# Rope tables and B/C rows of a state-space scan laid out in halves instead of interleaved pairs

## The chip, the cores and the metric

The kernel runs on one core of one Trainium2 chip. The metric is the device time of one execution in microseconds (us); lower is better. Most executions of this kernel agree within a few tenths of a per cent.

## The reference, cut to what matters

The program is four layers in a row (a state-space mixer, a mixture-of-experts FFN, a linear attention, a dequantized FFN). The change touches the first one alone. There, 2 batches of 2048 tokens go through 64 heads with a state of 8 x 64 each:

```
zxbcdt = x @ W_in                          # z, xs, Braw (64), Craw (64), dt_raw (64 heads)
dt  = softplus(dt_raw + dt_bias)
Bh  = rms(Braw) + B_bias[head]             # the same 64 rows for all heads, a bias for each head
Ch  = rms(Craw) + C_bias[head]
phi = cumsum(dt) * rope_freqs[head]        # 32 angles for each head and token
rope: r1 = v[0::2]*cos(phi) - v[1::2]*sin(phi)     # pairs (even row, odd row)
      r2 = v[0::2]*sin(phi) + v[1::2]*cos(phi)
h   = exp(-exp(A_log)*dt) * h + u outer Bh         # scan over tokens
y   = h . Ch                                       # over the 64 rows of the state
```

The 64 state rows are summed over in both products, so their order is free as long as B, C, the biases and the signs keep the same one.

## The kernel before, in words

`project_and_decay` (lines 105 to 385) does the projections in 16 steps, one for each chunk of 128 tokens of both batches, and stores its results in scratch tensors in DRAM. Its SP queue (`store`, L180 to L210) writes the normalized B and C rows (`bcn`, 64 rows of B and 64 of C on the partitions) with six DMAs in each step: every row is written twice for two heads side by side, and a second time with even and odd rows swapped, 512 KB in all. Then it writes the decay pieces, their negatives, phi, et, u and wu.

`state_space_scan` (lines 388 to 980) follows. It has 64 steps: 16 chunks c, and in each of them 4 groups k of 16 heads. A step number below is t = 4c + k. Its instructions stand written out one after the other, without a loop. In step t:

- DVE makes eight rounds of four products each (`products`, L923 to L939): bias added to the C or B rows, which lie in PSUM, times a cosine or a sine table (`cs`, `sn`). It also makes eight masks (`p_M`, L943), the outputs of the step before (L960, L964), and near its end the new state (`p_SR`, L953), which waits for PE's `ns` product (L733).
- POOL adds the products up (`p_CR` L606, `p_BR` L610), reduces angles of later steps (`turns`, L597) and spreads u (`stage_u`, L589).
- PE makes scores, exponents, transposes and outputs; ACT makes exponentials, copies from PSUM, and the sines and cosines of step t + 2 (`sines`, L811 and L814). For each new chunk ACT copies the B and C rows to PSUM (`held_bc`, L780).
- SP issues every transfer, in program order. A wait of SP holds back all that stands behind it.

The tables: ACT makes cosines and sines in narrow tiles `c4`, `s4` (named p_tr_c and p_tr_s in the trace), 32 frequency rows for each of 4 heads on 128 partitions. DVE wants them as `cs`, `sn`, each row for both members of its pair. SP's `expand` (L493 to L503) makes that copy from SBUF to SBUF with 8 DMAs of 256 KB in each step: 64 partitions of the narrow tile go to every second partition of the wide one. Step t of SP sends the tables of step t + 1, once ACT has made them and DVE is through with the buffer's last use. DVE's first product of a step waits for all 8 (L928), and so does POOL's next write to the narrow sine tile (L596).

The order of SP in step t is: `load_phi(t+3)`, `load_g(t+1)` (two small loads GR, two of 12 rows GL), `load_last` (store of y, load of et), `expand(t+1)`, `load_u(t+1)`, in steps with k = 1 `load_bc(c+1)` (one DMA of 512 KB), and `load_wu(t+1)`, which waits for PE's `ns` product.

Of the kernel before, what the change touches and what calls it, by code (L numbers as in the profile page):

```python
# [22 lines left out]
NB = 4  # L23
# [79 lines left out]
def project_and_decay(nc, held, I, W):  # L103

    with ExitStack() as ctx:
# [54 lines left out]
        ph_ps = ps("ph_ps")  # L160
        xs_ps = [ps(f"xs_ps{b}") for b in range(BATCH)]
        et_ps = [ps(f"et_ps{b}") for b in range(2)]
        NST = 12

        block = ctx.enter_context(nc.Block())

        @block.sync
        def _(e):
            for dst, src in ((w_bc, I["w_bc"]), (w_dt, I["w_dt"]), (w_xs, I["w_xs"])):
                e.dma_start(dst[:, :, :], src.rearrange("(k p) n -> p k n", p=P)).then_inc(S["const_in"], 16)  # L170
            e.dma_start(bias[:, :], on_all_partitions(I["dt_bias"])).then_inc(S["const_in"], 16)
            e.dma_start(nA_bc[:, :], on_all_partitions(I["A_log"])).then_inc(S["const_in"], 16)
            e.dma_start(nA_hm[:, :], I["A_hm"]).then_inc(S["const_in"], 16)
            e.dma_start(triu[:, :], I["c_triu"]).then_inc(S["const_in"], 16)
            e.dma_start(tril[:, :], I["c_tril"]).then_inc(S["const_in"], 16)
            e.dma_start(blk[:, :], I["c_blk"]).then_inc(S["const_in"], 16)
            e.dma_start(sel[:, :, :], I["c_sel"]).then_inc(S["const_in"], 16)

            def load(t, p):
                at_least(e, S["xs_mm"], t, 2, -2)  # L180
                for b in range(BATCH):
                    e.dma_start(xT[:, p, :, b, :],
                                I["xT"].rearrange("(k p) (b c l) -> p k b c l", p=P, b=BATCH, l=L)[:, :, b, bass.ds(t, 1), :]
                                .rearrange("p k c l -> p k (c l)")).then_inc(x_in[p], 16)

            def store(t, p):
                c = bass.ds(t, 1)
                def out(dst, src):
                    e.dma_start(dst, src).then_inc(stored[p], 16)
                at_least(e, S["bcn_ok"], t, 1, 1)  # L190

                bcd = W["bc"][c, :, :, :, :].rearrange("c h r n t -> (c r) h n t")
                for n in range(2):
                    rows = bcn[NS * n:NS * n + NS, p, :]
                    out(bcd[:, :, 2 * n, :], repeat(rows, 2))
                    for m in range(2):
                        out(bcd[m:NS:2, :, 2 * n + 1, :], repeat(rows[1 - m:NS:2, :], 2))
                at_least(e, S["neg_ok"], t, 1, 1, S["prep"])
                out(W["pieces"][c, :, :, :].rearrange("c a r t -> (c r) a t"), pieces[:, p, :, :])
                out(W["negs"][c, :, :, :].rearrange("c a r t -> (c r) a t"), negs[:, p, :, :])  # L200
                at_least(e, S["phi_ok"], t, 2, 2)
                out(W["phi"][c, :, :].rearrange("c r t -> (c r) t"), phi[:, p, :])

                at_least(e, S["et_ok"], t, 2, 2)
                out(W["et"].rearrange("(k c) r t -> c r k t", k=NB)[c, :, :, :].rearrange("c r k t -> (c r) k t"),
                    zero[:, :, :] if isinstance(t, int) and t == 0 else et[:, p, :, :])
                at_least(e, S["u_ok"], t, 2, 2)
                out(W["u"][c, :, :, :].rearrange("c b l d -> (c l) b d"), u[:, p, :, :])
                at_least(e, S["wu_ok"], t, 2, 2)
                out(W["wu"][c, :, :, :].rearrange("c b l d -> (c l) b d"), wu[:, p, :, :])  # L210

            e.wait_ge(S["prep"], 8)
            load(0, 0)
            load(1, 1)

            def step(t, p, more=True):
                store(t, p)
                if more:
                    load(t + 2, p)
            step(0, 0)  # L220
            step(1, 1)
            with e.Fori(1, NC // 2 - 1) as j:
                step(j * 2, 0)
                step(j * 2 + 1, 1)
            step(NC - 2, 0, False)
            step(NC - 1, 1, False)
            for p in range(2):
                e.wait_ge(stored[p], 16 * NST * NC // 2)
# [160 lines left out]
def state_space_scan(nc, held, I, W):  # L389
# [5 lines left out]
    with ExitStack() as ctx:  # L395
# [70 lines left out]
        def _(e):  # L466
# [11 lines left out]

            def load_bc(c):
                at_least(e, S["bcp_ok"], c, 4, 0)  # L480
                e.dma_start(bc[:, :, :], W["bc"][c, :, :, :, :].rearrange("h r n t -> (h r) n t")).then_inc(S["bc_in"], 16)

            def load_phi(t, k, c):
                p = k % 2
# [8 lines left out]
            def expand(t, k):  # L493
                p = k % 2
                used, ready = count(e, t, 2 * NG, -2 * NG), count(e, t, 2, 2)
                if not (isinstance(t, int) and t < 2):
                    e.wait_ge(S["prodC"], used)
                    e.wait_ge(S["prodB"], used)
                for done, wide, narrow in (("cos_ok", cs, c4), ("sin_ok", sn, s4)):
                    e.wait_ge(S[done], ready)  # L500
                    for v in range(2):
                        for m in range(2):
                            e.dma_start(wide[m:P:2, p, v, :, :], narrow[64 * v:64 * v + 64, p, :, :]).then_inc(trig_in[p], 16)  # L503

            def load_g(t, k, c):
                p = k % 2
                if t >= 2:
                    e.wait_ge(S["x_mm"], place["D", t - 2, U - 1] + 1)
                for half in range(2):
                    r = 32 * half  # L510
                    e.dma_start(GR[r:r + 3, p, :, :], W["pieces"][c].rearrange("a (h k q) t -> a h k (q t)", h=4, k=NB)[:, half:4:2, k, :]
                                ).then_inc(g_in[p], 16)
                    e.dma_start(GL[r + 3:r + 15, p, :],
                                W["negs"][c].rearrange("a r t -> (a r) t").rearrange("(z k q) t -> z k (q t)", k=NB, q=NQ)[:, k, :]
                                ).then_inc(g_in[p], 16)

            def load_u(t, k, c):
                p = k % 2
# [19 lines left out]
            def step(t, k, c):  # L538
                final = isinstance(c, int) and c == NC - 1
                if not (final and k):  # L540
                    load_phi(t + 3, (k + 3) % NB, c + (k + 3) // NB)
                if not (final and k == NB - 1):
                    load_g(t + 1, (k + 1) % NB, c + (k + 1) // NB)
                load_last(t, k, c)
                if not (final and k == NB - 1):
                    expand(t + 1, (k + 1) % NB)
                    load_u(t + 1, (k + 1) % NB, c + (k + 1) // NB)
                if k == 1 and not final:
                    load_bc(c + 1)
                if t + 1 < LAST:  # L550
                    load_wu(t + 1, (k + 1) % NB, c + (k + 1) // NB)

# [22 lines left out]
        def _(e):  # L575
# [16 lines left out]

            def turns(s, p, u):
                if u == 0 and not (isinstance(s, int) and s < 2):
                    at_least(e, trig_in[p], s - p, 64, 0)
                at_least(e, S["mg_ok"], s, 3 * NQ, 3 * u + 3)  # L596
                e.tensor_tensor(s4[:, p, u, :], xt[:, u, :], mg[:, u, :], ALU.subtract).then_inc(S["rn_ok"], 1)  # L597

# [32 lines left out]
        def _(e):  # L631
# [4 lines left out]
            def exponents(t, p, q):  # L636
# [1 line left out]
                n = 2 * q  # L638
                i = place["D", t, n]
                if n == 0:  # L640
                    at_least(e, g_in[p], t - p, 4 * 8, 4 * 16)
                at_least(e, S["x_ok"], i, 1, 0)
                bank = [x_ps[(i + half) % 2] for half in range(2)]
                for turn in range(2):
# [131 lines left out]
        def _(e):  # L776
# [2 lines left out]

            def held_bc(c):  # L780

                at_least(e, S["bc_in"], c, 16, 16)
                for bank, rows, free in ((c_ps, 2, "prodC"), (b_ps, 0, "prodB")):
                    at_least(e, S[free], c, 2 * NG * NB, 0)
                    e.activation(bank[:, 0:CT], bc[:, rows, :], ACT.Copy).then_inc(S["bcp_ok"], 1)
# [122 lines left out]
        def _(e):  # L908
# [13 lines left out]
            def products(t, k, c, g):  # L922
                p = k % 2  # L923
                if g == 0:
                    at_least(e, trig_in[p], t - p, 64, 128)
                if k == 0 and g == 0:
                    at_least(e, S["bcp_ok"], c, 4, 2)
                at_least(e, S["rotC"], t, NG, g - 1)  # L928
# [1496 lines left out]
def build(nc, I, out):  # L2425
    def scratch(name, shape, dt=F32):
        return nc.dram_tensor("scratch_" + name, shape, dt, kind="Internal").ap()
    W = {"bc": scratch("bc", (NC, 2, NS, 4, CT)), "phi": scratch("phi", (NC, NH, CT)),
         "pieces": scratch("pieces", (NC, 3, NH, CT), BF16), "negs": scratch("negs", (NC, 3, NH, CT), BF16),
         "et": scratch("et", (NB * NC, P, CT)),  # L2430
         "u": scratch("u", (NC, BATCH, L, DI)), "wu": scratch("wu", (NC, BATCH, L, DI)),
# [29 lines left out]
def laid_out(x):  # L2461
# [4 lines left out]
    A["xT"] = np.ascontiguousarray(x["L0_attn_x"].reshape(TOK, DM).T)  # L2466
    w = x["L0_attn_W_in"]
    o = 2 * DI
    A["w_bc"] = np.concatenate([w[:, o:o + NS], w[:, o + NS:o + 2 * NS]], axis=1)
    A["w_dt"] = w[:, o + 2 * NS:]  # L2470
    A["w_xs"] = w[:, DI:2 * DI]
    A["w_z"] = w[:, :DI]
# [20 lines left out]
    A["c_cols"], A["c_rows"] = cols, rows  # L2493
    A["c_eye"] = np.concatenate([np.eye(P, dtype=f).reshape(2, 64, P).transpose(1, 0, 2)] * 2)
    A["c_low64"] = np.concatenate([np.where(np.arange(64)[:, None] > np.arange(64), f(-1e30), f(0))] * 2).astype(f)
    A["c_sign"] = np.where(r % 2 == 0, f(-1), f(1)).astype(f).reshape(P, 1)
    fr = x["L0_attn_rope_freqs"]

    freq = np.zeros((NB, P, NQ), f)
# [4 lines left out]
    for n, b in enumerate((x["L0_attn_B_bias"], x["L0_attn_C_bias"])):  # L2504
        for h in range(NH):
            k, g, half = h // HB, h % HB // 2, h % 2
            for m in range(2):
                beta[k, half * NS + m:half * NS + NS:2, 2 * n, g] = b[h, m::2]
                beta[k, half * NS + m:half * NS + NS:2, 2 * n + 1, g] = b[h, 1 - m::2]
    A["beta"] = beta  # L2510
    A["x"] = x["L0_attn_x"]
    A["w_out"] = x["L0_attn_W_out"]
# [51 lines left out]
```

## Time and profile before

| | us |
|---|---|
| median of 3 runs | 2913.74 (2901.74 to 2921.51) |
| the profiled execution | 2921.51 |
| its span | 2919.6 |
| busy in the span: PE, DVE, ACT, POOL | 2257.0, 1951.0, 1542.5, 1455.9 |
| DMA queue of SP (q1), share of 16 engines | 41.9% |

The span runs from the first to the last instruction of the program; about 2 us of the execution lie around it. Projections take the first 256 us, the scan the next 1350 or so, and the other layers the rest. Granted clock is given as a share of full speed, 2.4 GHz; 0.5 is 1.2 GHz.

### The profile page before, as it was taken

What the parts mean: (1) busy time and instruction counts of PE and PEld (TensorE: products, weight loads), DVE (VectorE), ACT (ScalarE), POOL (GpSimd) and SP (SyncE); (2) the same over time, 40 slices, a digit from 0 to 9 for tenths busy, and PEclk for the clock granted to TensorE, in tenths of its full rate; (3) what the DMA queues carried; (4) which work ended last, traced back from release to release, by engine and by line L of the source; (5) the groups of instructions that cost most, each with busy time, mean ns of one, the idle gap of its engine ahead of it and who ended that gap; (6) DMA issues with size and microseconds to landing.
All of it is one profiled execution on the core that took longest, in us unless ns stands there. A gap on an engine that the chain in (4) does not pass through costs nothing. (4 is left out here: it accounts for less than half of the span.)

```text
span 2919.6 us, 62599 instructions
## 1 busy us (share of the span) xinstructions
PE 2257.0 (77%) x19953; PEld 1645.7 (56%) x19954; DVE 1951.0 (67%) x5279; ACT 1542.5 (53%) x3098; POOL 1455.9 (50%) x2255
## 2 busy tenths in 40 slices
PE   7883788887888887887886488878588857768887
PEld 4552555555555555555555377756344435547887
DVE  3442999999999999999998133346422227766676
ACT  3445888889888888888883011135211112222222
POOL 1222877777777877877776000024211124433454
PEclk7775888999989899998987699988799979888898
DMA  4666656666666666666663733234222223321111
GB/s 135 179 183 169 172 156 171 163 173 159 165 164 163 172 160 170 167 168 165 159 170 97 227 98 97 86 116 144 91 69 70 69 67 112 121 85 48 43 43 37
DMA packets 292652, 379.63 MB, mean 130 GB/s; under 512 B 44644, under 2 KB 230310, under 8 KB 291942
## 3 DMA queue, kind: packets, MB, share of 16 engines
q1 hardware_dynamic: 275862, 337.17, 41.9%
q0 software_dynamic: 9872, 27.28, 2.8%
q10 hardware_dynamic: 6688, 12.23, 1.3%
q8 instruction: 131, 2.15, 0.3%
q14 instruction: 99, 0.81, 0.1%
HBM read 151.03 MB, written 91.29 MB: 83 GB/s over the span
## 5 line engine op out<-in xcount | busy, mean ns | idle before, releaser
L606 POOL TENSOR_TENSOR p_CR<-p_pc 128x256 f32<-128x256 f32 x512 | 373.5, 729 | 240.8 <-DVE p_pc L930 199.2
L687 PE MATMUL p_ps_sc<-p_CR,p_BR 64*128 64x128 f32 x4096 | 339.5, 311 | 77.4 <-DVE p_M L943 53.2
L610 POOL TENSOR_TENSOR p_BR<-p_pb 128x256 f32<-128x256 f32 x512 | 373.2, 729 | 27.1
L820 ACT ACTIVATE p_D<-p_ps_x 128x512 f32<-128x512 f32 x512 | 289.4, 592 | 153.0 <-PE p_ps_x L653 152.3
L687 PEld LDWEIGHTS p_ps_sc<-p_CR,p_BR 64*128 64x128 f32 x4096 | 288.7, 212 | 139.8 <-issue 112.3
L943 DVE TENSOR_TENSOR p_M<-p_ps_sc,p_D 128x512 f32<-128x512 f32 x512 | 328.3, 681 | 15.6 <-PE p_ps_sc L687 12.3
L930 DVE SCALAR_TENSOR_TENSOR p_pc<-p_ps_c,p_beta,p_cs 128x256 f32<-128x256 f32 x512 | 243.0, 475 | 40.4 <-DMA p_sn<-p_tr_s 20.8
L702 PE MATMUL p_ps_y<-p_M,p_uexp 128*32 128x128 f32 x4096 | 265.1, 278 | 3.2 <-ACT p_D L820 2.7
L930 DVE SCALAR_TENSOR_TENSOR p_pc<-p_ps_c,p_beta,p_sn 128x256 f32<-128x256 f32 x512 | 242.7, 474 | 0.0
L936 DVE SCALAR_TENSOR_TENSOR p_pb<-p_ps_b,p_beta,p_cs 128x256 f32<-128x256 f32 x512 | 242.7, 474 | 0.0
L936 DVE SCALAR_TENSOR_TENSOR p_pb<-p_ps_b,p_beta,p_sn 128x256 f32<-128x256 f32 x512 | 242.6, 474 | 0.0
L702 PEld LDWEIGHTS p_ps_y<-p_M,p_uexp 128*32 128x32 f32 x4096 | 212.2, 111 | 37.8 <-issue 28.4
L665 PE MATMUL p_ps_x<-p_ident,p_BR 128*128 128x128 f32 x960 | 155.9, 287 | 85.4 <-ACT p_D L820 78.3
L695 PE MATMUL p_ps_y<-p_CR,p_ST 128*32 128x128 f32 x2048 | 213.6, 287 | 0.0
L647 PE MATMUL p_ps_x<-p_low,p_eye 64*128 64x256 bf16 x1024 | 117.7, 313 | 118.4 <-ACT p_BT L826 90.4
L597 POOL TENSOR_TENSOR p_tr_s<-p_xt,p_mg 128x256 f32<-128x256 f32 x256 | 186.3, 728 | 30.0 <-ACT p_mg L801 22.8
L665 PEld LDWEIGHTS p_ps_x<-p_ident,p_BR 128*128 128x128 f32 x960 | 106.7, 145 | 124.8 <-POOL p_BR L610 63.5
L1700 POOL DMA_DIRECT2D scratch_ro<-p_o x72 | 39.0, 542 | 254.3 <-DVE p_o L1807 254.3
L1730 PE MATMUL p_ps_up<-k_w,p_xT 128*128 x288 | 128.7, 570 | 44.2 <-issue 43.6
L1801 DVE TENSOR_TENSOR p_h<-p_sa,p_ps_up 128x224 f32<-128x224 f32 x72 | 27.9, 388 | 189.8 <-ACT p_sa L1777 189.8
L2315 ACT ACTIVATE p_sg<-p_ps_g,k_gs 128x256 f32<-128x256 f32 x128 | 53.7, 471 | 188.8 <-PE p_ps_g L2252 188.8
L2195 POOL TENSOR_TENSOR p_hl<-p_h,p_hh 128x512 fp32r<-128x512 f32 x64 | 88.7, 1385 | 116.9 <-DVE p_hh L2378 116.9
(276 smaller groups left out, 5487.5 us busy)
## 6 DMA issues: line engine op xcount, KB each, us to landing
p_cs<-p_tr_c SPq DMA_DIRECT2D x256, 256.0 KB, 4.0
p_sn<-p_tr_s SPq DMA_DIRECT2D x256, 256.0 KB, 4.4
p_phib<-scratch_phi SPq DMA_DIRECT2D x256, 128.0 KB, 3.1
p_x<-scratch_rt SPq DMA_DIRECT2D x72, 128.0 KB, 2.0
scratch_ro<-p_o POOLq DMA_DIRECT2D x72, 128.0 KB, 2.0
p_xT<-in_xT SPq DMA_DIRECT2D x64, 128.0 KB, 3.0
scratch_u<-p_u SPq DMA_DIRECT2D x16, 512.0 KB, 3.9
scratch_wu<-p_wu SPq DMA_DIRECT2D x16, 512.0 KB, 5.1
```

The lines of the kernel that those rows point to most:

```text
L597: e.tensor_tensor(s4[:, p, u, :], xt[:, u, :], mg[:, u, :], ALU.subtract).then_inc(S["rn_ok"], 1)
L606: e.tensor_tensor(CR[:, p, g, :], pc[:, g % 2, 0, :], pc[:, g % 2, 1, :], ALU.add).then_inc(S["rotC"], 1)
L610: e.tensor_tensor(BR[:, p, g, :], pb[:, g % 2, 0, :], pb[:, g % 2, 1, :], ALU.add).then_inc(S["rotB"], 1)
L665: m = e.transpose(x_ps[i % 2][:, (g * 2 + b) * P:(g * 2 + b + 1) * P], BR[:, t % 2, 2 * q + g, b * L:(b + 1) * L], ident[:, :])
L687: m = e.matmul(sc_ps[half][:, (g * 2 + b) * L:(g * 2 + b + 1) * L], BR[half * 64:half * 64 + 64, p, 2 * q + g, b * L:(b + 1) * L], CR[half ...
L695: m = e.matmul(yx_ps[32 * q:32 * q + 32, b * L:(b + 1) * L], ST[:, k, g, b, 32 * q:32 * q + 32], CR[:, k % 2, 2 * q + g, b * L:(b + 1) * L ...
L702: m = e.matmul(yi_ps[32 * q:32 * q + 32, b * L:(b + 1) * L], uexp[:, p, b, 4 * q + h, :], M[:, m_slot(p, 2 * q + h % 2), (h // 2 * 2 + b) ...
L820: e.activation(D[:, n, :], x_ps[i % 2][:, :], ACT.Exp).then_inc(S["x_ok"], 1)
L930: e.scalar_tensor_tensor(out=pc[:, g % 2, n - 2, :], in0=c_ps[:, (n - 2) * CT:(n - 1) * CT], scalar=beta[:, k, n, g:g + 1], in1=tr[:, p, g ...
L936: e.scalar_tensor_tensor(out=pb[:, g % 2, n, :], in0=b_ps[:, n * CT:(n + 1) * CT], scalar=beta[:, k, n, g:g + 1], in1=tr[:, p, g % 2, g // ...
L943: e.tensor_tensor(M[:, m_slot(p, n), :], sc_ps[n % 2][:, :], D[:, n, :], ALU.mult).then_inc(S["m_ok"], 1)
L1730: m = e.matmul(up_ps[p][:, 0:2 * HID], xT[:, p, k, :], w13[:, k, bass.ds(x, 1), :].rearrange("p e n -> p (e n)"), start=(k == 0), stop=(k ...
```

## The change: rows in halves, smaller DMAs, another order on SP

The 64 rows of B and of C are ordered even rows first, then odd rows (by permuting columns of the weight, the sign and the biases on the host). The scratch tensor `bc` keeps 192 rows, some twice, and is written by four DMAs (192 KB) instead of six (512 KB); reading it takes eight DMAs of 64 KB instead of one of 512 KB. A table's copy goes to contiguous blocks of 32 partitions, with 16 DMAs of 128 KB for each step instead of 8 of 256 KB. The GL load is cut from one DMA of 12 rows to three of 4 rows, twice a step. On SP `load_u` stands ahead of `load_last`, and `load_bc` stands in steps with k = 2, ahead of `expand`, instead of in steps with k = 1 behind it. All counts that wait for these DMAs follow.

```diff
-        NST = 12
+        NST = 10
...
-                bcd = W["bc"][c, :, :, :, :].rearrange("c h r n t -> (c r) h n t")
-                for n in range(2):
-                    rows = bcn[NS * n:NS * n + NS, p, :]
-                    out(bcd[:, :, 2 * n, :], repeat(rows, 2))
-                    for m in range(2):
-                        out(bcd[m:NS:2, :, 2 * n + 1, :], repeat(rows[1 - m:NS:2, :], 2))
+                bcd = W["bc"][c, :, :].rearrange("c r t -> (c r) t")
+                out(bcd[0:64, :], bcn[0:64, p, :])
+                out(bcd[64:96, :], bcn[0:32, p, :])
+                out(bcd[96:160, :], bcn[64:128, p, :])
+                out(bcd[160:192, :], bcn[64:96, p, :])
...
-                e.dma_start(bc[:, :, :], W["bc"][c, :, :, :, :].rearrange("h r n t -> (h r) n t")).then_inc(S["bc_in"], 16)
+                for n, row in ((2, 96), (3, 128), (0, 0), (1, 32)):
+                    for h in range(2):
+                        e.dma_start(bc[h * 64:(h + 1) * 64, n, :],
+                                    W["bc"][bass.ds(c, 1), row:row + 64, :].rearrange("c r t -> (c r) t")).then_inc(S["bc_in"], 16)
...
-                    for v in range(2):
+                    for h in range(4):
                         for m in range(2):
-                            e.dma_start(wide[m:P:2, p, v, :, :], narrow[64 * v:64 * v + 64, p, :, :]).then_inc(trig_in[p], 16)
+                            r = h % 2 * 64 + m * 32
+                            e.dma_start(wide[r:r + 32, p, h // 2, :, :], narrow[h * 32:h * 32 + 32, p, :, :]).then_inc(trig_in[p], 16)
...
-                    e.dma_start(GL[r + 3:r + 15, p, :],
-                                W["negs"][c].rearrange("a r t -> (a r) t").rearrange("(z k q) t -> z k (q t)", k=NB, q=NQ)[:, k, :]
-                                ).then_inc(g_in[p], 16)
+                    for a in range(3):
+                        e.dma_start(GL[r + 3 + 4 * a:r + 7 + 4 * a, p, :],
+                                    W["negs"][c, a].rearrange("(h k q) t -> h k (q t)", h=4, k=NB)[:, k, :]).then_inc(g_in[p], 16)
...
                     load_g(t + 1, (k + 1) % NB, c + (k + 1) // NB)
+                    load_u(t + 1, (k + 1) % NB, c + (k + 1) // NB)
                 load_last(t, k, c)
+                if k == 2 and not final:
+                    load_bc(c + 1)
                 if not (final and k == NB - 1):
                     expand(t + 1, (k + 1) % NB)
-                    load_u(t + 1, (k + 1) % NB, c + (k + 1) // NB)
-                if k == 1 and not final:
-                    load_bc(c + 1)
...
-                    at_least(e, trig_in[p], t - p, 64, 128)
+                    at_least(e, trig_in[p], t - p, 128, 256)
...
-    A["c_sign"] = np.where(r % 2 == 0, f(-1), f(1)).astype(f).reshape(P, 1)
+    A["c_sign"] = np.where(r % NS < NS // 2, f(-1), f(1)).astype(f).reshape(P, 1)
```

The instructions of SP in a scan step with k = 1, from the end of `load_g` on, before the change (each name is the tile written and the tile or tensor read):

```order
L513 DMA p_GL<-scratch_negs 12x1024
L477 DMA scratch_y<-p_y 128x256
L536 DMA p_et<-scratch_et 128x256
L503 DMA p_cs<-p_tr_c 64x1024 x4
L503 DMA p_sn<-p_tr_s 64x1024 x4
L520 DMA p_u_in<-scratch_u 128x2x128
L481 DMA p_bc<-scratch_bc 128x1024
L526 DMA p_wu<-scratch_wu 128x2x128
```

The same stretch of SP in a step with k = 1 after the change:

```order
L517 DMA p_GL<-scratch_negs 4x1024 x3
L523 DMA p_u_in<-scratch_u 128x2x128
L476 DMA scratch_y<-p_y 128x256
L539 DMA p_et<-scratch_et 128x256
L506 DMA p_cs<-p_tr_c 32x1024 x8
L506 DMA p_sn<-p_tr_s 32x1024 x8
L529 DMA p_wu<-scratch_wu 128x2x128
```

The load of u moved ahead of the tables, the load of bc left this step, and each table's copy has eight DMAs instead of four.

The stretch of SP in a step with k = 2, from the end of `load_g` on, before the change:

```order
L513 DMA p_GL<-scratch_negs 12x1024
L477 DMA scratch_y<-p_y 128x256
L536 DMA p_et<-scratch_et 128x256
L503 DMA p_cs<-p_tr_c 64x1024 x4
L503 DMA p_sn<-p_tr_s 64x1024 x4
L520 DMA p_u_in<-scratch_u 128x2x128
L526 DMA p_wu<-scratch_wu 128x2x128
```

The same stretch of SP in a step with k = 2 after the change:

```order
L517 DMA p_GL<-scratch_negs 4x1024 x3
L523 DMA p_u_in<-scratch_u 128x2x128
L476 DMA scratch_y<-p_y 128x256
L539 DMA p_et<-scratch_et 128x256
L482 DMA p_bc<-scratch_bc 64x256 x8
L506 DMA p_cs<-p_tr_c 32x1024 x8
L506 DMA p_sn<-p_tr_s 32x1024 x8
L529 DMA p_wu<-scratch_wu 128x2x128
```

Here the eight loads of bc now stand ahead of the tables of the step that follows.

## Rows read from the trace of the kernel before

**Rows 1.** The page: DVE's busy tenths and PE's granted clock in 40 slices.
```profile
DVE  3442999999999999999998133346422227766676
...
PEclk7775888999989899998987699988799979888898
```

**Rows 2.** Windows, steps 25 to 28: stretch, its length, busy us, clock, DMA share, GB/s.
```profile
797.07:817.21 20.14, 16.69 (x221) 11.59 (x216) 18.94 (x45) 17.47 (x33) 16.23 (x29) 0.85 0.68 180
817.21:838.92 21.71, 18.12 (x232) 12.42 (x231) 19.23 (x45) 17.83 (x35) 16.13 (x28) 0.82 0.57 150
838.92:861.01 22.09, 18.57 (x255) 12.63 (x253) 19.13 (x45) 18.97 (x39) 16.12 (x28) 0.85 0.59 154
861.01:879.91 18.90, 14.61 (x216) 10.20 (x216) 18.86 (x45) 17.88 (x36) 16.08 (x28) 1.00 0.69 173
```

**Rows 3.** Waits of DVE in the scan, 300 to 1560 us.
```profile
DVE p_SR L953 <- issue: 55.8, 35, 2.1
DVE p_pc L930 <- issue: 17.4, 15, 1.5
```

**Rows 4.** Timeline of DVE in step 27, its instructions with idle time before them.
```profile
838.13 0.87 DVE L953 SCALAR_TENSOR_TENSOR p_SR<-p_SR,p_et,p_ps_ns 128x256 f32<-128x256 f32 x2 [1.71 <-issue]
...
859.26 0.87 DVE L953 SCALAR_TENSOR_TENSOR p_SR<-p_SR,p_et,p_ps_ns 128x256 f32<-128x256 f32 x2 [1.71 <-issue]
...
861.01 0.48 DVE L930 SCALAR_TENSOR_TENSOR p_pc<-p_ps_c,p_beta,p_cs 128x256 f32<-128x256 f32 x1 [0.88 <-issue]
```

**Rows 5.** Timeline of the SP queue in step 26 (k = 2): start, us taken, DMA.
```profile
819.56 0.43 SPq L513 DMA_DIRECT2D p_GL<-scratch_negs  x1
...
821.83 0.42 SPq L536 DMA_DIRECT2D p_et<-scratch_et  x1
824.60 3.17 SPq L503 DMA_DIRECT2D p_cs<-p_tr_c  x4
827.82 4.46 SPq L503 DMA_DIRECT2D p_sn<-p_tr_s  x4
832.32 0.69 SPq L520 DMA_DIRECT2D p_u_in<-scratch_u  x1
```

**Rows 6.** Timeline of SP and POOL in step 25: tables sent, and landed.
```profile
803.28 3.17 SPq L503 DMA_DIRECT2D p_cs<-p_tr_c  x4
...
815.21 0.73 POOL L597 TENSOR_TENSOR p_tr_s<-p_xt,p_mg 128x256 f32<-128x256 f32 x1 [0.34 <-DMA p_sn<-p_tr_s]
```

**Rows 7.** Tile view: issue ns min/median/max of a DMA; landing, p_sn, then p_cs.
```profile
L503 SPq DMA_DIRECT2D p_sn<-p_tr_s x256: 596/1158/1542, 278.1 to 1567.2; - x128
DMA to landing us min/median/max: 3.9/4.4/5.8
...
DMA to landing us min/median/max: 3.0/4.0/5.1
...
L513 SPq DMA_DIRECT2D p_GL<-scratch_negs x128: 387/432/502, 266.5 to 1553.7; - x128
...
L489 SPq DMA_DIRECT2D p_phib<-scratch_phi x256: 311/432/2057, 259.7 to 1511.9; - x128
...
L189 SPq DMA_DIRECT2D scratch_bc<-p_bcn x96: 599/604/712, 22.3 to 246.3; - x96
```

**Rows 8.** Timeline of PE in step 27: the same four matmuls twice.
```profile
841.16 0.39 PE L647 MATMUL p_ps_x<-p_low,p_eye 64*128 64x256 bf16 x4
...
853.07 0.61 PE L647 MATMUL p_ps_x<-p_low,p_eye 64*128 64x256 bf16 x4 [1.10 <-ACT p_BT L826]
```

**Rows 9.** Timeline of SP and ACT at the scan's start.
```profile
265.15 0.35 SPq L481 DMA_DIRECT2D p_bc<-scratch_bc  x1
...
269.69 0.37 ACT L785 ACTIVATE p_ps_c<-p_bc 128x256 f32<-128x256 f32 x1
```

**Rows 10.** Timeline of POOL and SP in the last projection step.
```profile
245.83 1.63 POOL L241 TENSOR_TENSOR p_negs<-p_none,p_pieces 64x768 bf16<-64x768 bf16 x1 [12.31 <-DVE p_pieces L375]
...
247.54 0.60 SPq L189 DMA_DIRECT2D scratch_pieces<-p_pieces  x1
```

More of the change, by code:

```diff
@@ L594, in turns @@
                 if u == 0 and not (isinstance(s, int) and s < 2):
-                    at_least(e, trig_in[p], s - p, 64, 0)
+                    at_least(e, trig_in[p], s - p, 128, 0)
                 at_least(e, S["mg_ok"], s, 3 * NQ, 3 * u + 3)
@@ L640, in exponents @@
                 if n == 0:
-                    at_least(e, g_in[p], t - p, 4 * 8, 4 * 16)
+                    at_least(e, g_in[p], t - p, 8 * 8, 16 * 8)
                 at_least(e, S["x_ok"], i, 1, 0)
@@ L780, in held_bc @@
             def held_bc(c):
-                at_least(e, S["bc_in"], c, 16, 16)
+                at_least(e, S["bc_in"], c, 128, 128)
                 for bank, rows, free in ((c_ps, 2, "prodC"), (b_ps, 0, "prodB")):
@@ L2427, in scratch @@
         return nc.dram_tensor("scratch_" + name, shape, dt, kind="Internal").ap()
-    W = {"bc": scratch("bc", (NC, 2, NS, 4, CT)), "phi": scratch("phi", (NC, NH, CT)),
+    W = {"bc": scratch("bc", (NC, 192, CT)), "phi": scratch("phi", (NC, NH, CT)),
          "pieces": scratch("pieces", (NC, 3, NH, CT), BF16), "negs": scratch("negs", (NC, 3, NH, CT), BF16),
@@ L2468, in laid_out @@
     o = 2 * DI
-    A["w_bc"] = np.concatenate([w[:, o:o + NS], w[:, o + NS:o + 2 * NS]], axis=1)
+    A["w_bc"] = np.concatenate([w[:, o:o + NS:2], w[:, o + 1:o + NS:2], w[:, o + NS:o + 2 * NS:2], w[:, o + NS + 1:o + 2 * NS:2]], axis=1)
     A["w_dt"] = w[:, o + 2 * NS:]
@@ L2507, in laid_out @@
             for m in range(2):
-                beta[k, half * NS + m:half * NS + NS:2, 2 * n, g] = b[h, m::2]
-                beta[k, half * NS + m:half * NS + NS:2, 2 * n + 1, g] = b[h, 1 - m::2]
+                beta[k, half * NS + m * 32:half * NS + m * 32 + 32, 2 * n, g] = b[h, m::2]
+                beta[k, half * NS + m * 32:half * NS + m * 32 + 32, 2 * n + 1, g] = b[h, 1 - m::2]
     A["beta"] = beta
```

## The prediction

> **What bounds the kernel now.** I read the page first, then the busy time by stretches, the waits, and last the timelines of single queues. The busy tenths show that only one long part is near its limit on one engine: DVE stands at 9 from about 260 to 1600 us, the scan [rows 1]. The stretches of four scan steps in a row (25 to 28, cut at DVE's first product) show that DVE has 18.9 to 19.2 us of work in each, while the steps last 20.14, 21.71, 22.09 and 18.90 us [rows 2]. The last of the four has no idle time, and there PE has its full clock; the others idle 1.2, 2.5 and 3.0 us at a clock of 0.82 to 0.85. So the scan is bound by DVE, with a slack of 6.7 us in four steps that PE and ACT cause. DVE's idle time stands mainly before the new state, 55.8 us in 35 waits, and before the first product of a chunk, 17.4 us in 15 [rows 3]; both kinds are seen in step 27, 1.71 and 0.88 us [rows 4]. DMA engines are busy 57 to 69% of such a step [rows 2]: no limit as an average, but a transfer can come late.
>
> The transfer that matters is the copy of the tables. The reader should see how near it already is. In step 25 SP sends the first table at 803.28, and POOL's write to the sine tile is released by the landing of the last at 815.21 [rows 6]; step 26 needs it at 817.21 [rows 2]. That copy takes 11.9 us with 2.0 us to spare. In step 26 the issues run from 824.60 to 832.28 [rows 5]; the last began some 1.2 us before that end (1158 ns is the median) and lands 4.4 us after its start [rows 7], at 835.5. Step 27 starts at 838.92 [rows 2], so 3.4 us are to spare there. DVE itself never waits for tables in the steady scan; SP waits for ACT's cosines instead, from 822.25 to 824.60, 2.35 us [rows 5].
>
> **Projections.** Two stores fewer in each of 16 steps, and 320 KB less. SP's cost per store is 0.60 us [rows 7], so SP gains 1.3 us a step, but it waits for other engines there. In the last step the pieces go out at 247.54, just after POOL finished their negatives at 247.46 (245.83 + 1.63) [rows 10]: the six stores of bc are hidden behind that. The gain is 0, and at most 1.3 us where the last stores land sooner.
>
> **Work ahead of the tables.** Four GL loads more cost 0.43 us each with 0.05 between issues [rows 5, 7], 1.9 us. The load of u, now ahead of the tables, adds 0.45 (it took 0.69 behind the full queue, where it stood [rows 5]). Together 2.35 us, which is just SP's wait for the cosines in step 26: covered there, in part uncovered where the wait is shorter. In steps with k = 2 eight loads of bc come on top. No row shows such a load (DRAM to 64 partitions, 64 KB). The nearest is the load of phi to 32 partitions, 0.43 us; the store of bc from 32 or 64 partitions takes 0.60 [rows 7]. With 0.05 between them this makes 3.85 us, at most 5.2; I take 3.85, since phi is a load too. SP would reach the tables at 822.25 + 2.35 + 3.85 = 828.45 instead of 824.60.
>
> What is queued behind the tables is the load of wu. SP was through at 833.0 (832.32 + 0.69) and had 5.9 us left in the step [rows 2, 5]; with the longer copy (below) it ends near 838.7, as step 27 starts, so the next step's loads lose almost nothing. The moved load of u waits for POOL's last use of that buffer, in the step before; if POOL were late, the tables would now wait behind it, but the old place comes only some 8 us later and no row of DVE's waits points to it.
>
> **The copy itself.** The bytes are the same, the DMAs twice as many and half as big. Before, most issues of p_sn were held up by the queue (0.60 is the lowest, 1.16 the median) [rows 7], so 256 KB went each 1.2 us: it was paced by the DMA engines. Sixteen issues at 0.60 us plus 0.04 take 10.2 us: now SP sets the pace. I take 0.60 because both nearest forms with a part of SBUF's partitions as source, the lowest p_sn issue and bc's stores from 64 and 32 partitions, take it [rows 7]. The last issue then starts 9.6 us in and, with an emptier queue, lands 3.0 us later, the lowest landing of p_cs [rows 7]: 12.6 us instead of 10.9, or 1.7 us longer. If an issue takes 0.43 us as phi's, the engines keep the pace and the copy stays at 10.9. If the queue fills as before behind slow issues, 4.4 us replace 3.0 and it takes 14.0.
>
> The trace shows that the copy runs at 256 KB in about 1.2 us, some 215 GB/s [rows 7]. The Trainium skill (SBUF — State Buffer, section "Door 1: The DMA port swizzle") says that partitions 0 to 63 reach only 8 of the 16 DMA ports, no more than 0 to 31 do, with a ceiling near 218 GB/s. By that rule, the old source, 64 partitions of one half, was already held to that rate, as the trace agrees. The new destination loses half its ports too; by an estimate from the page 2.1 MB would still take 9.6 us if reads and writes have ports of their own, and my sum would stand.
>
> **The sum.** Step 27's tables land at 828.45 + 12.6 = 841.05 and are wanted at 838.92: a stall of 2.1 us. Low end: bc loads at 0.43 and a copy of 10.9 give 839.35, 0.4 us. High end: bc loads at 0.60 and a copy of 14.0 give 843.8, 4.9 us. There are 15 such steps: 32 us, from 6 to 73. Not all of it reaches the end. Step 27 idles 3.0 us today in waits on PE and ACT, which a late start can fill [rows 2, 4]; but PE gets its first operands late as well, and step 28 has no slack. None absorbed and all absorbed bound it; I take half, 16 us. In the other 45 steps or so the copy's 1.7 us meet 2.0 us to spare, as in step 25, with SP's start later here and there. I charge 0.3 us for each on average, 14 us, and half of that, 7. At the scan's start ACT takes bc at 269.69, 4.5 us after its one issue [rows 9]. Eight issues end at 269.0 and land about 2 us later: 1.3 us late, and with the longer copy 3 us before DVE starts. Sum: 16 + 7 + 3 = +26 us, on the profiled execution's 2921.5 us, 2947.5. The median is 7.8 us below that execution, so against it 2913.7 + 26 = 2940. The time outside the scan stays.
>
> **Rivals.**
>
> *B, the DMA engines keep the pace.* Issues from 32 partitions may cost 0.43 us as phi's loads do [rows 7]. Then only the k = 2 steps lose 0.4 us each and the idle time swallows it: 2914 to 2920. For it: phi's row. Against it: the 0.60 us of bc's stores from 32 rows.
>
> *C, the smaller copies run slower on the engines.* Source and destination of one DMA now lie in 32 neighbouring partitions each. If an issue then needs 0.75 us on average, the copy takes 16 x 0.79 + 3.0 = 15.6 us, 4.7 more. Steps with 2 to 3.4 us to spare then stall by 1.3 to 2.7, the k = 2 steps by 5. That is 45 x 1.8 + 15 x 5 = 156 raw, near 80 with half absorbed and less if PE's waits shrink too; I price it at +60, 2974. For it: the queue was full in all these steps. Against it: the bytes are the same and were held by the source's half before.
>
> *D, faster: PE's slow stretches go.* In step 27 the same four matmuls take 0.39 us and, after a gap of 1.10, 0.61 us [rows 8]; the clock is granted at 0.85 there and 1.00 in step 28 [rows 2]. A step at the full clock lasts 18.9 us. A changed rhythm of table landings moves PE's gaps. If one of the three slow steps of each chunk kept the full clock, 15 x 2.6 = 39 us would go: 2875. It decides from the point where PE's gaps in such a step stay as short as in step 28. For it: 73 us of DVE's idle time hang on it [rows 3]. Against it: the change adds delays and takes no work from PE or ACT.
>
> **How the numbers follow.** The forecast has a chance of 0.50, with +5 to +45 us as its own range; B 0.20, C 0.19, D 0.11. A measurement of this kernel can tell about 1% (29 us) from no change. Of the forecast's half, 0.28 lies within 1% and 0.22 above. B gives 0.17 within and 0.03 faster, C 0.19 slower, D 0.06 faster and 0.05 within. Sums: faster 0.09, same 0.50, slower 0.41. The range goes from 2905, which leaves out the better half of D, to 2985, which takes in C's price but not the ends where nothing is absorbed.
>
> **What would show it.** Right: issues of p_cs and p_sn near 0.60 us; DVE's first product in steps with k = 3 ended by a landing of p_sn, about 15 waits of 2 us; the eight bc loads at 0.43; steps with k = 3 longer than 22.1 us. Wrong: no DVE wait for p_sn (B); such waits in nearly every step (C); a clock near 1.00 and steps near 19 us in a row (D). If waits are there and the time is unchanged, more was absorbed than half.

## The result, and the profile after

The changed kernel takes 2984.44 us in the median of 4 runs (2970.6 to 2996.77), the kernel before 2909.96 us (2901.74 to 2921.51) beside it. The ratio is 1.0246, with a 95% interval of 1.0211 to 1.0280: slower by 2.5%, some 72 us. The forecast was +26 us, with +5 to +45 as its own range. The time lies just inside the wide range of 2905 to 2985 us, whose upper end was set for the price of rival C.

The time lies in the scan. The busy time by stretches of the kernel after, for 13 whole chunks (DVE's first product of step 8 to that of step 60), and then for steps 25 to 28 as in [rows 2] (length, then busy PE, PE's weight loads, DVE, ACT, POOL, clock, DMA share, GB/s):

```profile
448.78:1579.69 1130.91, 872.59 (x11848) 610.66 (x11848) 988.18 (x2289) 933.48 (x1819) 836.45 (x1459) 0.89 0.64 156
814.61:834.97 20.36, 16.84 (x244) 11.96 (x238) 19.04 (x44) 18.18 (x37) 16.02 (x28) 0.92 0.65 159
834.97:860.34 25.37, 19.40 (x280) 13.39 (x280) 18.94 (x45) 22.25 (x42) 16.01 (x28) 0.93 0.62 149
860.34:880.78 20.44, 14.22 (x182) 10.32 (x184) 18.94 (x44) 13.19 (x30) 17.14 (x31) 0.83 0.70 175
880.78:899.89 19.11, 14.46 (x220) 10.04 (x220) 18.95 (x45) 18.09 (x36) 15.00 (x25) 1.00 0.66 155
```

The same 13 chunks of the kernel before:

```profile
450.38:1516.36 1065.98, 868.75 (x11857) 598.26 (x11853) 987.78 (x2289) 936.72 (x1821) 838.12 (x1456) 0.89 0.63 166
```

Every engine has the work it had, and PE the same mean clock, 0.89. A chunk takes 87.0 us (1130.91 / 13) instead of 82.0. Times 15 chunks that is 75 us, all of the loss. Most of it stands in one step of four: step 26 (k = 2) takes 25.37 us instead of 21.71 [rows 2]. Steps differ from chunk to chunk, so here are the means over the 13 chunks, read from the timelines: the length of a step (from DVE's first product to that of the next step), then what the SP queue does in a chunk (issues with the short gaps between them, and waits). Three kernels of the experiments below stand beside the two.

| us | before | changed | bc_one_load | tiny8 | full_tiny8 |
|---|---|---|---|---|---|
| step with k = 0 | 18.9 | 19.9 | 19.4 | 19.0 | 19.5 |
| k = 1 | 20.4 | 20.7 | 20.5 | 20.6 | 20.5 |
| k = 2 | 21.4 | 25.8 | 20.8 | 22.4 | 26.6 |
| k = 3 | 21.3 | 20.7 | 20.7 | 20.1 | 20.6 |
| SP's issues in a chunk | 60.5 | 83.2 | 78.3 | 66.5 | 83.6 |
| SP's waits in a chunk | 21.4 | 3.7 | 3.2 | 15.8 | 3.6 |

In the changed kernel the step with k = 2 is 4.3 us longer and the one behind it gives back 0.6; the steps with k = 0 and 1 add 1.3.

The waits of DVE in the scan (300 to 1560 us) name the cause, against [rows 3]: waits for tables, of which there were none, are now the longest, and the waits before the new state fell from 55.8 to 28.2 us (the view names no releaser for them; by the kernel that instruction waits for PE's `ns` product):

```profile
DVE p_pc L933 <- DMA p_sn<-p_tr_s: 107.7, 31, 8.2
DVE p_SR L956 <- issue: 28.2, 23, 1.7
DVE p_pc L933 <- issue: 13.2, 8, 1.7
```

So DVE waits 108 us for tables, and other waits shrank by 32 us (27.6 before p_SR, 4.2 before p_pc). The rest, 76 us, is the loss.

And this is the timeline of the SP queue through the slow step 26, where [rows 5] had a wait of 2.35 us ahead of the tables:

```profile
833.21 0.59 SPq L529 DMA_DIRECT2D p_wu<-scratch_wu  x1
833.85 1.92 SPq L491 DMA_DIRECT2D p_phib<-scratch_phi  x4
835.80 0.80 SPq L514 DMA_DIRECT2D p_GR<-scratch_pieces  x1
836.65 1.10 SPq L517 DMA_DIRECT2D p_GL<-scratch_negs  x3
837.79 0.77 SPq L514 DMA_DIRECT2D p_GR<-scratch_pieces  x1
838.61 1.10 SPq L517 DMA_DIRECT2D p_GL<-scratch_negs  x3
839.76 0.40 SPq L523 DMA_DIRECT2D p_u_in<-scratch_u  x1
840.26 0.51 SPq L476 DMA_DIRECT2D scratch_y<-p_y  x1
840.82 0.43 SPq L539 DMA_DIRECT2D p_et<-scratch_et  x1
841.29 6.28 SPq L482 DMA_DIRECT2D p_bc<-scratch_bc  x8
847.68 5.00 SPq L506 DMA_DIRECT2D p_cs<-p_tr_c  x8
852.73 5.82 SPq L506 DMA_DIRECT2D p_sn<-p_tr_s  x8
858.59 0.59 SPq L529 DMA_DIRECT2D p_wu<-scratch_wu  x1
```

There is no wait in it, only gaps of about 0.1 us and less. From one load of wu to the next SP issues for 25.38 us (833.21 to 858.59), and the step lasts 25.37. The issue of the last table ends at 858.55, and DVE's first product of step 27 waits for it:

```profile
860.34 0.48 DVE L933 SCALAR_TENSOR_TENSOR p_pc<-p_ps_c,p_beta,p_cs 128x256 f32<-128x256 f32 x1 [6.39 <-DMA p_sn<-p_tr_s]
```

In this step the eight loads of bc took 6.28 us. Over the 15 chunks they took 5.3 us in the mean and 5.0 in the median.

The waits of SP show the same for the whole scan, first of the kernel after, then of the kernel before. SP used to wait 207 us for PE's `ns` product and 108 us for the cosines; it was a queue with time to spare. Now these are 37 and 10 us:

```profile
SPq L529 <- PE p_ps_ns L736: 37.3, 24, 3.2
...
SPq L502 <- ACT p_tr_c L814: 9.9, 10, 3.3
```

```profile
SPq L526 <- PE p_ps_ns L733: 207.1, 58, 5.2
SPq L500 <- ACT p_tr_c L811: 107.6, 59, 6.7
```

The projections moved little. DVE's first product of the scan stands at 277.0 us, 8.9 earlier than before, but kernels below with unchanged projections have it at 274.8 (tiny8) and 288.2 (order_bc8), so no gain is shown there.

### The profile page after: what moved, and what is told of

Read it like the earlier page. It is cut to its first block and busy times, and to the rows that moved or that the text cites. A ratio compares the mean times of both kernels' runs of the same rounds, so it can differ in the third digit from the quotient of the medians.

```text
span 2988.2 us, 63411 instructions
## 1 busy us (share of the span) xinstructions
PE 2247.6 (75%) x19953; PEld 1651.9 (55%) x19954; DVE 1957.2 (65%) x5279; ACT 1539.1 (52%) x3098; POOL 1452.5 (49%) x2255
## 5 line engine op out<-in xcount | busy, mean ns | idle before, releaser
L705 PE MATMUL p_ps_y<-p_M,p_uexp 128*32 128x128 f32 x4096 | 291.5, 296 | 2.9 <-ACT p_D L823 2.5
L705 PEld LDWEIGHTS p_ps_y<-p_M,p_uexp 128*32 128x32 f32 x4096 | 230.2, 119 | 44.2 <-issue 31.9
L698 PE MATMUL p_ps_y<-p_CR,p_ST 128*32 128x128 f32 x2048 | 228.5, 305 | 0.0
```

The source lines that it names most:

```text
L698: m = e.matmul(yx_ps[32 * q:32 * q + 32, b * L:(b + 1) * L], ST[:, k, g, b, 32 * q:32 * q + 32], CR[:, k % 2, 2 * q + g, b * L:(b + 1) * L ...
L705: m = e.matmul(yi_ps[32 * q:32 * q + 32, b * L:(b + 1) * L], uexp[:, p, b, 4 * q + h, :], M[:, m_slot(p, 2 * q + h % 2), (h // 2 * 2 + b) ...
```

## The experiments

Theory 1 after the result: the price is SP's time to issue. The change added issues until SP had hardly a wait left in a step, and then further ones ahead of the tables lengthen the chunk. The rival, theory 2: the transfers themselves are slow, since they are small, lie in one half of the partitions, or put 512 KB ahead of the tables. "Chunk" below is the stretch from step 8 to step 60 divided by 13, as above; "table waits" are DVE's waits for p_sn in the scan.

| kernel | ratio to before (95%) | chunk us | table waits us |
|---|---|---|---|
| before | 1 | 82.0 | none |
| changed | 1.0246 (1.0211 to 1.0280) | 87.0 | 107.7 |
| tables16 | 0.9966 (0.9944 to 0.9988) | 81.4 | 9.6 |
| order_only | 1.0005 (0.9984 to 1.0025) | 81.9 | none |
| bc_one_load | 1.0002 (0.9975 to 1.0029) | 81.3 | 37.5 |
| bc_behind | 1.0134 (1.0091 to 1.0177) | 85.6 | 81.7 |
| full_tiny8 | 1.0263 (1.0236 to 1.0290) | 87.1 | 99.0 |
| order_bc8 | 1.0064 (1.0038 to 1.0091) | 82.3 | 23.8 |
| gl_one | 1.0153 (1.0121 to 1.0185) | 84.4 | 59.0 |
| bc_gl_one | 0.9995 (0.9966 to 1.0023) | 81.3 | 6.4 |
| bc_spread | 1.0134 (1.0107 to 1.0162) | 84.5 | 95.1 |
| tiny8 | 0.9995 (0.9981 to 1.0010) | 82.2 | 17.3 |
| tables16_again | 0.9987 (0.9970 to 1.0003) | 81.1 | 12.8 |

**tables16: only the copy in sixteen DMAs.**

```diff
-                    for v in range(2):
+                    for h in range(4):
                         for m in range(2):
-                            e.dma_start(wide[m:P:2, p, v, :, :], narrow[64 * v:64 * v + 64, p, :, :]).then_inc(trig_in[p], 16)
+                            r = h % 2 * 64
+                            e.dma_start(wide[r + m:r + 64:2, p, h // 2, :, :], narrow[h * 32:h * 32 + 32, p, :, :]).then_inc(trig_in[p], 16)
```

> The kernel before, with the tables' copy in 16 DMAs of 32 partitions instead of 8 of 64, rows still interleaved, all else as before. Theory 1 (SP's issue time is the price): an issue takes 0.60 us, the copy 12.6 us instead of 10.9, SP still has spare time in each step; DVE waits for tables in a few steps only, ratio to before 1.000 to 1.006. Theory 2 (the DMA engines are slower with small copies confined to one half of the partitions): the issues are held up to 1 us and more, the copy takes over 14 us, DVE waits in most steps, ratio 1.015 or more.

The tile view of p_sn in this kernel (issue ns min/median/max, and landing):

```profile
L504 SPq DMA_DIRECT2D p_sn<-p_tr_s x512: 463/597/1675, 274.3 to 1553.6; - x171
...
DMA to landing us min/median/max: 2.5/2.7/3.8
```

An issue takes 0.60 us and lands after 2.7, as the prediction took it (0.60 and 3.0). Sixteen copies cost nothing here: 0.9966, below the expected 1.000 to 1.006, and 0.9987 in tables16_again. Theory 2 falls for copies of this size where SP has room. The gain was not expected.

**order_only: only the new order on SP.** The kernel before, with this edit:

```diff
+                    load_u(t + 1, (k + 1) % NB, c + (k + 1) // NB)
                 load_last(t, k, c)
+                if k == 2 and not final:
+                    load_bc(c + 1)
                 if not (final and k == NB - 1):
                     expand(t + 1, (k + 1) % NB)
-                    load_u(t + 1, (k + 1) % NB, c + (k + 1) // NB)
-                if k == 1 and not final:
-                    load_bc(c + 1)
```

> The kernel before with the new order on SP alone: u's load ahead of the tables, and bc's single load of 512 KB ahead of the tables in steps with k = 2. Theory 1 (issue time): two issues more ahead of the tables, 0.9 us, within SP's wait for the cosines: ratio 0.997 to 1.003. Theory 2 (bytes ahead of the tables in the DMA engines): 512 KB delay the tables by some 2.4 us, against 3.4 us to spare in these steps; together with the moved u it would eat it up and cost 0 to 1 us in 15 steps, and with a slower engine more: 1.000 to 1.006, and DVE waits for p_sn in these steps.

1.0005, and DVE never waits for a table. That ratio fits both theories; what speaks against theory 2 is that no wait for p_sn appears. On this queue 512 KB ahead of the tables do no harm; bc_one_load below tests them on the full one.

**bc_one_load: the changed kernel with bc stored and loaded as before.**

```diff
-                for n, row in ((2, 96), (3, 128), (0, 0), (1, 32)):
-                    for h in range(2):
-                        e.dma_start(bc[h * 64:(h + 1) * 64, n, :], ...)
+                e.dma_start(bc[:, :, :], W["bc"][c, :, :, :, :].rearrange("h r n t -> (h r) n t")).then_inc(S["bc_in"], 16)
```

> The changed kernel, but bc is kept in scratch as before (six stores, 512 KB) and read by one DMA at the new place (k = 2, ahead of the tables). Bytes ahead of the tables are the same, issues are one instead of eight. Theory 1: step k = 2 shrinks from 25.8 us by about 4 to 5 us, most of the loss goes: ratio to before 1.003 to 1.010. Theory 2 (bytes): steps with k = 2 stay near 25 us, ratio 1.018 or more.

1.0002, below what theory 1 gave: all of the loss goes, with the same 512 KB ahead of the tables in one DMA. The stretches of this kernel, steps 24 to 27:

```profile
768.57:788.96 20.39, 15.74 (x242) 11.12 (x240) 18.94 (x45) 19.26 (x38) 16.08 (x28) 1.00 0.65 160
788.96:809.36 20.40, 16.64 (x234) 11.68 (x234) 18.94 (x44) 17.53 (x34) 16.04 (x28) 0.92 0.66 160
809.36:829.79 20.43, 15.94 (x253) 11.46 (x252) 18.94 (x44) 17.89 (x35) 16.03 (x28) 1.00 0.72 190
829.79:848.69 18.90, 13.33 (x205) 9.66 (x203) 18.86 (x45) 17.39 (x36) 16.29 (x29) 1.00 0.69 169
```

DVE still waits 37.5 us for tables, and the chunk is no longer than before: other waits of DVE are shorter by as much (before p_SR 31.0 us instead of 55.8, before p_pc 3.7 instead of 17.4). That much lateness is absorbed whole, though SP has only 3.2 us of waits left in a chunk. What the eight loads add on top is not absorbed.

**bc_behind: the eight loads at their old place.**

```diff
-                if k == 2 and not final:
-                    load_bc(c + 1)
                 if not (final and k == NB - 1):
                     expand(t + 1, (k + 1) % NB)
+                if k == 1 and not final:
+                    load_bc(c + 1)
```

> The changed kernel, with bc's eight loads at the old place (k = 1, behind the tables). Theory 1a (SP's queue is full as a whole): the eight issues of 0.6 us lengthen the step after by as much wherever they stand, ratio 1.015 to 1.025. Theory 1b (only the place ahead of the tables costs, SP has room elsewhere): ratio 1.003 to 1.010, steps with k = 2 near 21 us.

1.0134 lies between the two bounds, just under the lower one of theory 1a; 1a was nearer. The step with k = 2 still takes 24.12 us (834.31 to 858.43): the loads stand behind one step's tables, but still ahead of the next step's. Its chunk is 85.6 us, so 1.4 of the 5.7 us between bc_one_load and the changed kernel come from the place; the other 4.2 stay with the eight issues at the old place too.

**full_tiny8: bc_one_load with eight tiny DMAs in the place of the eight loads.**

```diff
                 if k == 2 and not final:
                     load_bc(c + 1)
+                    for i in range(8):
+                        e.dma_start(spare[0:64, i:i + 1], I["c_sign"][0:64, :]).then_inc(S["spare"], 16)
```

> The kernel bc_one_load (ratio 1.000 to before) with eight DMAs of one float for each of 64 partitions (256 bytes each, into a tile that nobody reads) behind bc's one load, ahead of the tables, in steps with k = 2. Theory 1 (issue time on a full queue): such an issue to 64 partitions takes about 0.6 us as bc's loads do, 5.1 us in a step; steps with k = 2 grow from 20.8 to 25 or 26 us as in the changed kernel, ratio 1.020 to 1.026. Theory 2 (the bytes or small packets of bc's loads): 2 KB are nothing, steps with k = 2 stay near 21 us, ratio 0.998 to 1.004.

This decides between the theories: 2 KB in eight DMAs, added to a kernel at 1.0002, give 1.0263, as much as 512 KB in eight. The timeline of its SP queue in step 26, and the length of that step:

```profile
843.74 0.45 SPq L482 DMA_DIRECT2D p_bc<-scratch_bc  x1
844.23 5.01 SPq L551 DMA_DIRECT2D p_spare<-in_c_sign  x8
849.34 5.00 SPq L505 DMA_DIRECT2D p_cs<-p_tr_c  x8
854.39 5.78 SPq L505 DMA_DIRECT2D p_sn<-p_tr_s  x8
```

```profile
835.61:861.93 26.32, 22.29 (x309) 15.51 (x307) 19.28 (x45) 21.38 (x41) 15.97 (x28) 0.86 0.61 146
```

Theory 2 falls for bc's loads too. Nor did the copies behind them slow down: in the steps with k = 2, DVE's first product starts 12.9 to 13.0 us after the first table's issue in the mean of the changed kernel, of bc_behind, full_tiny8 and gl_one alike.

**order_bc8 and tiny8: the same eight where SP has time to spare.** order_bc8 is order_only with bc read in eight DMAs of 64 KB; tiny8 is the kernel before with the eight tiny DMAs of full_tiny8 ahead of the tables in steps with k = 2. The edit of load_bc in order_bc8:

```diff
-                e.dma_start(bc[:, :, :], W["bc"][c, :, :, :, :].rearrange("h r n t -> (h r) n t")).then_inc(S["bc_in"], 16)
+                for n in (2, 3, 0, 1):
+                    for h in range(2):
+                        e.dma_start(bc[h * 64:(h + 1) * 64, n, :], W["bc"][c, h, :, n, :]).then_inc(S["bc_in"], 16)
```

> The kernel order_only (ratio 1.000) with bc read in eight DMAs of 64 KB instead of one of 512 KB, ahead of the tables in steps with k = 2. SP has some 5 us to spare in such a step. Theory 1: the tables go out 8 x 0.64 - 0.6 = 4.5 us later less SP's wait of 0.6 to 1.6 us for the cosines, the margin of 2.9 us covers all but about 1 us, part of which is absorbed: ratio 1.001 to 1.005; the eight loads cost little where SP's queue is not full. Theory 2 (the loads themselves are slow on the engines): the loss is the same as in the changed kernel, ratio 1.015 or more.

> The kernel before with eight DMAs of one float for each of 64 partitions ahead of the tables in steps with k = 2, where SP's queue has some 5 us to spare. Theory 1: the tables go out 5.1 us later less SP's wait of 1.5 to 2.3 us for the cosines, 3 us against a margin of 3.3 us: ratio 1.000 to 1.005, against 1.026 for the same eight on the full queue. Rival (eight issues cost their 5 us wherever they stand): 1.02 or more.

tiny8 came out at 0.9995 and order_bc8 at 1.0064, a little above its range. SP's queue in step 26 of tiny8:

```profile
815.66 6.34 SPq L548 DMA_DIRECT2D p_spare<-in_c_sign  x8
822.11 3.12 SPq L504 DMA_DIRECT2D p_cs<-p_tr_c  x4
825.27 4.41 SPq L504 DMA_DIRECT2D p_sn<-p_tr_s  x4
829.73 0.72 SPq L521 DMA_DIRECT2D p_u_in<-scratch_u  x1
```

and the lengths of its steps 26 and 27:

```profile
810.57:833.15 22.58, 19.03 (x263) 13.10 (x263) 19.16 (x45) 19.39 (x38) 15.00 (x25) 0.85 0.60 151
833.15:852.24 19.09, 15.00 (x232) 10.59 (x230) 18.94 (x44) 17.18 (x35) 17.16 (x31) 1.00 0.69 184
```

The step with k = 2 grows here as well, from 21.4 to 22.4 us in the mean, and the next one shrinks from 21.3 to 20.1. On the full queue the same eight DMAs take the step with k = 2 from 20.8 us (bc_one_load) to 26.6 (full_tiny8). The difference lies there and not in the step behind it. In the kernel before, the tables land 3.2 us before they are wanted in a step with k = 2 (mean, by the median landing), and SP waits for the cosines ahead of them; in bc_one_load that margin is 0.3 us, since the longer copy and the other added issues have used it up. So the same 5 to 6 us of issues are nearly free where there is a margin (0.9995) and are paid in full where there is none (1.0263).

The step behind a late one gives little back. In the changed kernel DVE's first product of step 28 waits for something else and not for tables:

```profile
880.78 0.48 DVE L933 SCALAR_TENSOR_TENSOR p_pc<-p_ps_c,p_beta,p_cs 128x256 f32<-128x256 f32 x1 [1.47 <-issue]
```

Against the 21.3 us of the kernel before, the step with k = 3 takes 19.9 to 20.7 us in the changed kernel, bc_behind, full_tiny8, gl_one, tiny8 and order_bc8, whether the step ahead of it came 1.0 or 5.1 us longer. It holds 18.9 us of DVE's work, so there is not much more to win back.

Why order_bc8 costs 0.6% more than tiny8 is open. In the two profiled executions (2935.12 and 2917.12 us) a chunk is as long in one as in the other (82.3 and 82.2 us), and 13.4 of the 18.0 us between them lie ahead of the scan's first product (288.2 against 274.8 us), in projections that no edit touched. In the steady scan the eight loads cost some 0.4 us in a chunk (82.3 against 81.9 in order_only).

**gl_one and bc_gl_one: fewer GL loads.** The changed kernel, and bc_one_load, with

```diff
-                    for a in range(3):
-                        e.dma_start(GL[r + 3 + 4 * a:r + 7 + 4 * a, p, :],
-                                    W["negs"][c, a].rearrange("(h k q) t -> h k (q t)", h=4, k=NB)[:, k, :]).then_inc(g_in[p], 16)
+                    e.dma_start(GL[r + 3:r + 15, p, :], ...)
```

> The changed kernel with GL read by one DMA of 12 rows in each half as before (two issues a step instead of six). Theory 1 (SP's queue is full in every step): SP gets back 1.2 us of issues and 0.2 us of gaps in each of 64 steps, mostly seen in the steps with k = 2, where SP sets the length: 2 to 5 us less per chunk, ratio to before 1.008 to 1.018. Theory 1b (only what stands in steps with k = 2 counts): 15 x 1.4 = 21 us less, ratio 1.017. Rival (issues of GL do not matter since DVE or PE set the pace): ratio 1.022 to 1.027.

> The changed kernel with both bc's one load (and six stores) and GL's one load of 12 rows: what is left of the change are rows in halves, the tables' copy in 16 DMAs of 32 neighbouring partitions, and the order on SP. SP then has 1 to 2 us to spare in a step. Theory 1: as fast as tables16, ratio to before 0.995 to 0.999. If neighbouring partitions made the copy slower than interleaved ones (ports), its copies would take longer than the 13.2 us of tables16 and the ratio lie above 1.002.

gl_one gives back 0.9% (1.0153), within theory 1's range, though the GL loads carry only 48 KB a step and no engine waits for them after the start of the scan. Their price is that they stand on SP ahead of the tables. It is not paid in full: with four issues fewer in each step SP's issues fall from 83.2 to 76.8 us in a chunk, and the chunk is 2.6 us shorter, as only the step with k = 2 has its tables late every time. bc_gl_one, 0.9995 (expected 0.995 to 0.999), holds rows in halves, sixteen copies to neighbouring partitions and the new order on SP, and is as fast as before within 0.3%. From the first issue to the last landing its copies take 12.7 us in the mean, as in tables16, where the rows are interleaved. So the layout is shown neither to cost nor to bring anything.

**bc_spread: two, four and two loads in the steps with k = 0, 1, 2.**

```diff
-                if k == 2 and not final:
-                    load_bc(c + 1)
+                if k < 3 and not final:
+                    load_bc(c + 1, ((0,), (1, 2), (3,))[k])
```

> The changed kernel with bc's eight loads spread over the steps with k = 0, 1 and 2 (two, four, two), ahead of the tables in each. The number of SP's issues is unchanged. Theory 1 (each step is as long as the longer of SP's work in it and of the compute chain, and SP can hardly work ahead over steps): steps with k = 1 take 19.4 + 2.6 = 22 us, with k = 0 and k = 2 about 20.7 us, the chunk 84 us instead of 87.0: ratio 1.010 to 1.018. If SP's sum over a chunk alone counted (4 x 19.4 + 5.1 = 82.7 us), 1.003 to 1.009. If the loads' number is the price wherever they stand, 1.022 or more.

1.0134 and 84.5 us per chunk, as theory 1 had it; the steps with k = 0 to 3 take 20.5, 22.7, 21.0 and 20.4 us. Here SP waits only 1.1 us in a chunk, and its issues add up to 83.3 us, not the 82.7 that the expectation reckoned. Spread like this, the sum sets nearly the whole time. With the same sum of 83.2 us but all eight loads in one step the chunk is 87.0 us: the other steps then have waits of SP that the slow one cannot use.

**tables16_again.**

> The kernel tables16 once more, with five rounds, since it came out ahead of the kernel before (0.9966). If that is real the ratio is again 0.995 to 0.999; if it was chance, its interval holds 1.000.

0.9987, and the interval (0.9970 to 1.0003) holds 1, while the first time it did not (0.9944 to 0.9988). A gain of 0.1 to 0.3% stays unsettled. In both traces the chunk is a little shorter, 81.4 and 81.1 us instead of 82.0.

## Why the prediction was wrong in size

The direction, the place (tables late in the step after k = 2) and the reason (issues on SP ahead of them) came out as forecast. The forecast size was about a third of what was measured. Three terms of the sum failed: the price of the eight bc loads, the half that was taken as absorbed, and the 0.3 us for each of the other steps. By its steps, with means over the 13 chunks:

- *Projections: 0.* Nothing in the result speaks against it; the spread of that stage (275 to 288 us) hides anything of 1 us.
- *Work ahead of the tables in every step, 2.35 us.* From the first GL issue to the end of et's it was 4.60 us in step 26 instead of 2.69 [rows 5]: 1.9 us, a little less. Mostly it was covered by SP's wait, as forecast: in the steps with k = 0, 1 and 3 the tables' issues begin 0.4, 1.3 and 0.0 us later than before, counted from the start of the step.
- *The eight bc loads, 3.85 us.* This failed. They took 5.3 us in the mean of 15 times, 5.0 to 6.4, at 0.60 each. The price had been taken from phi's load, and the store's 0.60 was only the upper bound; the right value was that bound, 5.2. The tables of the step after k = 2 were sent 5.8 us later in the step (12.9 us into it instead of 7.1).
- *The copy, 12.6 us instead of 10.9.* Right: 12.9 us instead of 11.1.
- *The stall.* The margin of 3.4 us in step 26 was near the mean of 3.2. So the step with k = 2 grew by 5.8 + 1.8 - 3.2 = 4.4 us (4.3 measured), where the forecast had 2.1. DVE's wait ahead of step 27 is even longer, 6.39 us, because DVE, held back, no longer waits elsewhere in the step.
- *SP's room.* That SP's added work would hardly delay the step behind the slow one held: with k = 3 the tables begin 6.7 us into the step, as before. What the text did not add up is SP's round in the other steps: 20.3 us between two loads of wu (812.87 to 833.21) in a step of 20.4 us. SP's issues take 83.2 us in a chunk, more than the 82.0 us that a chunk took before.
- *The other 45 steps, 0.3 us each.* This failed. The steps with k = 0 and 1 grew by 1.3 us together, 20 us in 15 chunks, where 7 were forecast after absorption.
- *Half absorbed.* This failed. Of the 4.3 us by which the slow step grows, the next gives back 0.6. That leaves 3.7 us in a chunk, 56 us in all, where 16 were forecast. The kernels above show why a share was the wrong form: the step with k = 3 gave back 0.6 to 1.4 us however late it began. In the sum of DVE's waits three tenths were absorbed (32 of 108 us), in bc_one_load, with smaller delays, all of 37.5.

Together 56 + 20 = 76 us, against 16 + 7; the 3 us at the scan's start are hidden in its spread.

The Trainium skill (DMA: Bandwidth & Descriptors, section "Issuing engines are not separate DMA queues") calls a sequencer's time to initiate a DMA "usually small relative to the DMA itself". For one DMA the trace agrees: a table's copy takes 0.60 us to issue and lands 2.4 us after its start. Added up on one queue it is not small here: full_tiny8's eight issues of 256 bytes each cost 2.6% of the program, as much as eight of 64 KB.

Of the rivals, B (no loss) fell with the 0.60 us issues. C (slow engines) came near the time, 2974, for a reason that full_tiny8 refutes. D did not come in the changed kernel: the mean clock of the scan is 0.89, as before. A little of it may be in tables16, bc_one_load and bc_gl_one, whose clock is 0.91 to 0.92 and whose chunk is 81.3 to 81.4 us; that it is the cause was not tried.

## What to carry to other kernels

Add up a DMA queue's whole round, issues with their gaps, and hold it against the length of the step, before and after; then look how long before its use the last awaited transfer lands in each step. While there is a margin an added issue ahead of it is free (tiny8, 0.9995); once there is none it is paid in full (full_tiny8, 1.0263). Splitting a load into eight costs eight issues however few bytes they carry; where rows must be split, split those of a queue that has room, and spread them over the steps (bc_spread gave back 1.1%).

## What the runs showed that was not expected

- An issue's time hardly depends on the bytes where nothing holds it up: 0.60 us in the median to 64 partitions for 64 KB and for 256 bytes alike, as for the tables' copies from 32 partitions, and 0.43 to 0.45 for bc's single load of 512 KB to 128 partitions ahead of the tables (bc_one_load, order_only). Phi's load to 32 partitions takes 0.43. What decides between the two prices was not tried.
- The second and third of three GL loads of 4 rows take 0.29 us, the first 0.43.
- Now and then one issue takes far longer than its neighbours. Among the 15 groups of eight an issue of over 1.0 us stands in 4 of the changed kernel, 2 of full_tiny8 and 8 of tiny8 (the longest there is 1.92 us, for 256 bytes). What it waits for was not tried.
- Landing times fall with size: in the median 2.4 us (changed) and 2.7 (tables16) for copies of 128 KB, and 4.0 and 4.4 for the kernel before's of 256 KB. That SP no longer issues faster than the engines move would fit, and was not tried.
